# Two-layer kernel on one core: where the splits of four matrices are done ahead of the first layer, and the order of work at the change of layers

## The chip, the core and the metric

The kernel runs on one core of one Trainium2 chip. Its engines work side by side, each through an instruction list of its own: TensorE (PE, with its weight loads as PEld), VectorE (DVE), ScalarE (ACT), GpSimd (POOL) and SyncE (SP, which only issues transfers). They wait for each other through semaphores. The metric is device time in microseconds (us) of one execution, the median of the runs shown.

## The reference

A batch of 2048 tokens of 512 numbers goes through two layers. In the first, each token belongs to one of four experts by its id (25000 ids in four equal parts, the last open-ended), and one matrix of 512 x 512, `ctx_2048[e]`, is gate, up and down projection at once. In the second, each token goes to two of eight experts, each a gated network of inner width 64 with a low-rank side branch.

```python
x = x + _L0_xattn_ref(_layernorm(x, axis=-1), itok_BxS_13_99985, ctx_2048, ctx_2048, ctx_2048)
x = x + _L0_ffn_ref(_layernorm(x, axis=-1), L0_ffn_G, L0_ffn_gate_w, L0_ffn_up_w, L0_ffn_down_w, L0_ffn_lora_A, L0_ffn_lora_B)
...
    g = jax.nn.silu(jnp.einsum('bsd,fd->bsf', hidden_states, Wg[e]))
    u = jnp.einsum('bsd,fd->bsf', hidden_states, Wu[e])
    y = jnp.einsum('bsf,df->bsd', g * u, Wd[e])
    out = jnp.where((expert_ids == e)[..., None], y, out)
...
    scores = jax.nn.softmax(jnp.einsum('bsh,he->bse', x, G), axis=-1)
    value, indices = jax.lax.top_k(scores, TOPK)
    gated = gate * up
    out = jnp.einsum('bsef,bse,ehf->bsh', gated, w, down_w)
    lr = jnp.einsum('bsh,erh->bser', x, lora_A)
    out = out + LORA_SCALE * jnp.einsum('bser,bse,ehr->bsh', lr, w, lora_B)
```

## The kernel before

**Numbers in two parts.** Matrix products run on 32-bit numbers split into a rounded part (`..._hi`) and the rest (`..._lo`). One logical product is three passes: high times high, high times low, low times high. ACT makes the rounded part of a matrix; DVE or POOL subtracts it from the whole to get the rest (`split_ctx`). Each of the four matrices of the first layer is subtracted in two halves of 128 x 1024.

**Ahead of the first layer.** The ids are sorted on chip into `STEPS` = 19 tiles of 128 tokens, each tile of one expert. By the order of the tiles, step 0 uses matrix 0, step 1 matrix 1, steps 2 and 3 matrix 2, the rest matrix 3. POOL gathers the token rows of a step (`gather`, L384) and takes the reciprocal root for the normalisation (`inverse_deviation`, L391). SP loads the four matrices, the last only when the first gather has landed. DVE takes the statistics of a step (`statistics`, L748 to L754) and normalises (`normalise`, L762). PE does `WARM` = 40 spare products of 128 columns (L1115) whose result nobody reads, then turns step 0 (`turn_x`, L1123).

**The first layer.** PE takes a step's tile through `l1_first` (L1223 to L1228), then turns its activation (`turn_act`, L1129), then does `l1_second`. DVE's loop, in order, holds at pass k: `residual(k - 2)` (L785) and its statistics, `lo_act(k - 1)`, `statistics(k + 3)` with `normalise(k + 2)` inside it, `l1_gate(k)` (L777, which makes the activation that `turn_act` turns), `lo_x(k + 1)`. So `turn_act(1)` stands behind `normalise(3)`, which waits for POOL's reciprocal root of step 3.

**Towards the second layer.** Each finished tile is routed: softmax numerator, top two of eight (`choose`, L799 on), a place in the list of its expert (`owners`, `places`, L861). Tiles go in five batches: (0, 4), (4, 8), (8, 13), (13, 16), (16, 19). POOL scatters a batch's rows into two tables in memory, `rows_a` and `rows_b` (`scatter`, L408: one indirect transfer per tile and table). In POOL's loop over k, an `inverse_deviation2` (L397) stands ahead of the scatters of the same pass.

**The second layer.** 44 pairs of a tile and an expert, in two phases of 22. A pair is turned on PE (`tx`, L1266), split on ACT and DVE (`hi2`, L561 and `lo2`, L947), multiplied (`up`, L1280 and L1287), gated, turned (`ta`, L1298), and multiplied down (`down`, L1315 to L1318); DVE scales the result by its gate and in the first phase adds the row itself (`pair_finish`, L983); POOL stores it (`store`, L436). Pairs 0 to 6 need only tiles that batches ahead of the last surely fill, so they start early (`EARLY`); pair 7 and all later ones need the complete list, made by `last_list` and `last_listed` (L908 to L937) after the last batch's places are known.

**What sets the order.** Every engine's list is written out by hand. Between step 18 and pair 7 the pairs 0 to 6 are woven by hand with the routing of tiles 17 and 18 and the making of the last list.

Of the kernel before, what the change touches and what calls it, by code (L numbers as in the profile page):

```python
# [14 lines left out]
P = 128  # L15
# [45 lines left out]


# [25 lines left out]
WARM = 40  # L88


def build(nc, x, token_ids, ctx_t, w_up, w_route, w_down, out):
    rows_a, rows_b = (nc.dram_tensor(n, [XROWS, ROW], F32, kind="Internal").ap() for n in ("rows_a", "rows_b"))

    with ExitStack() as stack:
# [50 lines left out]
        neg_mean2, var_eps2, rstd2 = (sb(n, [P, STEPS]) for n in ("neg_mean2", "var_eps2", "rstd2"))  # L145
        neg_half, neg_one, table_warm = sb("neg_half", [P, 1]), sb("neg_one", [P, 1]), sb("table_warm", [P, 1])
# [69 lines left out]
        def x2T_of(t):  # L216
# [13 lines left out]
        ctx_hi_ready, ctx_lo_half_ready, ctx_lo_ready = (  # L230
            sem(n) for n in ("ctx_hi_ready", "ctx_lo_half_ready", "ctx_lo_ready"))
# [31 lines left out]
        o_ready, pair_done = sem("o_ready"), sem("pair_done")  # L263
        stored = [sem(f"stored{i}") for i in range(ORING)]
# [103 lines left out]
        def _(pool):  # L368
# [5 lines left out]
            nc.gpsimd.memset(fill_a[:, 0:DEST], 0.0)  # L374
# [38 lines left out]
            def split_ctx(e, half, ready):  # L413
                pool.wait_ge(ctx_hi_ready, e + 1)
                lo, whole, hi = ctx_half(e, half)
                nc.gpsimd.tensor_tensor(lo, whole, hi.bitcast(F32), ALU.subtract).then_inc(ready, 1)
# [5 lines left out]

            def store(s):

                if s < PHASE:
                    pool.wait_ge(pair_done, s + 1)
                else:
                    pool.wait_ge(evicted, s - PHASE + 1)
# [30 lines left out]

            def scatters(k):  # L460
                for b, (t0, t1) in enumerate(BATCHES[:3]):
                    if b == 2 and k in (t1 + 4, t1 + 5):
                        for t in range(t0, t1):
                            scatter(t, k - t1 - 4)
# [16 lines left out]
            before_last, last = (range(*BATCHES[b]) for b in (LAST - 1, LAST))  # L481
            for t in before_last:
                scatter(t, 0)
            for t in before_last[:-1]:
                scatter(t, 1)
            inverse_deviation2(LAST)
            scatter(before_last[-1], 1)
            for t in last:
                scatter(t, 0)
            for s in range(PAIRS):  # L490
                store(s)
                if 1 <= s < 1 + len(last):
                    scatter(last[s - 1], 1)
# [4 lines left out]
        def _(sc):  # L498
# [81 lines left out]

            def evict(s):
# [20 lines left out]
            for e in range(E1 - 1):  # L602
                split_ctx_hi(e)
            hi_x(0)
            split_ctx_hi(E1 - 1)
# [21 lines left out]
            centre(STEPS - 2)  # L627
            hi2(1)
            copy_b(0)
            copy_x2T(STEPS - 2)  # L630
            centre(STEPS - 1)
            copy_x2T(STEPS - 1)
            gate_silu(0)
            copy_logits(STEPS - 2)
            hi2(2)
            copy_b(1)
            ah2(0)
            copy_logits(STEPS - 1)
            gate_silu(1)
            put_stats(LAST)  # L640
            hi2(3)
            copy_b(2)
            route_exp(LAST)
            ah2(1)
            gate_silu(2)
            hi2(4)
            for i in range(3, 5):
                pair_iteration(i)
            for i in range(5, 7):
                copy_b(i)  # L650
                ah2(i - 1)
                gate_silu(i)
# [6 lines left out]
        def _(dve):  # L659
# [66 lines left out]
            def split_ctx(e, half):  # L726
# [705 lines left out]
```

## Time and profile before

| what | value |
|---|---|
| median of 3 runs | 312.31 us (311.23 to 312.39) |
| profiled execution | 310.1 us |
| its span, first to last instruction | 308.3 us |
| mean granted TensorE clock in it | 0.933 of full speed |
| busy share of the span | PE 86%, PEld 74%, DVE 74%, ACT 49%, POOL 53% |
| MATMUL instructions | 1653 |

The profiled execution is 2.2 us below the median, and its span 1.8 us below its own time. Shares are means over stages: the kernel has a head, a first layer of 19 steps, a change of layers, a second layer of 44 pairs and a tail, and each has a limit of its own.

### The profile page before, as it was taken

How to read it: one execution, taken by the hardware profiler on the slowest of the kernel's cores; microseconds unless marked ns; L12 is line 12 of the kernel's file. 1: busy time of each engine (PE TensorE's matmuls, PEld its weight loads, DVE VectorE, ACT ScalarE, POOL GpSimd, SP SyncE). 2: the span in 40 equal slices, each digit the busy share in tenths (PEclk: the TensorE clock that was granted, in tenths of full speed). 3: DMA queues.
4: the chain of work that ended last, by engine and by line, in shares of the span. 5: the costliest groups of instructions: out<-in, count | busy, mean ns of one | idle time of the engine just before them, and what ended most of it. 6: DMA issues, size and time to landing. Idle time of an engine off the chain costs nothing. (4 is left out here: it accounts for less than half of the span.)

```text
span 308.3 us, 6154 instructions
## 1 busy us (share of the span) xinstructions
PE 266.6 (86%) x1653; PEld 229.4 (74%) x1653; DVE 227.5 (74%) x701; ACT 151.5 (49%) x375; POOL 163.0 (53%) x159
## 2 busy tenths in 40 slices
PE   0668999999999999999996899577999999999910
PEld 0646788888788888888884788466899999999800
DVE  8686858669988898888855859665999976667600
ACT  3533434444444454444534254324566678888810
POOL 3669314533378837862178540752353537777760
PEclk9968999999999999999996895969999999999965
DMA  7563999511033103410036661368877758998830
GB/s 270 201 214 84 330 266 357 196 34 37 9 139 115 56 26 143 158 68 2 0 137 200 215 202 41 114 181 263 258 213 184 232 139 153 238 220 116 105 48 0
DMA packets 23279, 45.97 MB, mean 149 GB/s; under 512 B 4540, under 2 KB 8636, under 8 KB 22656
## 3 DMA queue, kind: packets, MB, share of 16 engines
q1 hardware_dynamic: 13760, 23.74, 26.2%
q0 software_dynamic: 9488, 21.84, 26.1%
q8 instruction: 16, 0.26, 0.4%
q14 instruction: 15, 0.12, 0.1%
HBM read 24.49 MB, written 25.80 MB: 163 GB/s over the span
## 5 line engine op out<-in xcount | busy, mean ns | idle before, releaser
L436 POOL DMA_INDIRECT out<-pair_out,dest_now x37 | 48.9, 1323 | 32.0 <-DVE pair_out L983 12.3
L513 ACT ACTIVATE aT_hi<-p_aT 128x512 fp32r<-128x512 f32 x19 | 11.3, 597 | 56.8 <-PE p_aT L1129 45.5
L1223 PE MATMUL p_y<-ctx_hi,aT_hi 128*128 x76 | 32.6, 429 | 1.0 <-DVE rec L785 1.0
L1223 PE MATMUL p_h<-ctx_hi,xT_hi 128*128 x72 | 29.9, 415 | 1.4 <-ACT xT_hi L509 1.4
L1224 PE MATMUL p_y<-ctx_lo,aT_hi 128*128 x76 | 30.9, 406 | 0.0
L384 POOL DMA_INDIRECT xin<-x,gather_row x19 | 20.1, 1057 | 18.1 <-DVE rec L785 14.0
L408 POOL DMA_INDIRECT rows_a<-rec,dest x19 | 18.9, 996 | 18.1 <-DVE dest L861 10.3
L1224 PE MATMUL p_h<-ctx_lo,xT_hi 128*128 x72 | 28.4, 394 | 0.0
L391 POOL TENSOR_TENSOR rstd<-var_eps,neg_half 128x1 f32<-128x1 f32 x19 | 12.7, 668 | 25.3 <-DVE var_eps L754 25.2
L1315 PE MATMUL p_y<-down_hi,aT_hi 80*128 x44 | 22.1, 502 | 0.0
L408 POOL DMA_INDIRECT rows_b<-rec,dest x19 | 18.7, 982 | 5.6 <-issue 5.6
L1228 PE MATMUL p_y<-ctx_hi,aT_lo 128*128 x76 | 21.3, 402 | 0.0
L1151 PEld LDWEIGHTS p_rt<-route_w,x2T 128*128 128x128 f32 x144 | 18.8, 191 | 1.5
L785 DVE TENSOR_TENSOR rec<-p_y,xin 128x512 f32<-128x512 f32 x19 | 13.1, 689 | 9.2 <-PE p_y L1228 9.2
L1228 PE MATMUL p_h<-ctx_hi,xT_lo 128*128 x72 | 19.8, 396 | 0.0
L524 ACT ACTIVATE rec<-rec,neg_mean 128x512 f32<-128x512 f32 x19 | 13.8, 724 | 11.8 <-DVE var_eps L794 11.4
L574 ACT ACTIVATE gate<-t 128x64 f32<-128x64 f32 x44 | 11.3, 257 | 16.8 <-DVE t L965 15.9
L947 DVE TENSOR_TENSOR xT_odd<-p_a,xT_odd 128x512 fp32r<-128x512 f32 x22 | 15.1, 685 | 5.7 <-issue 4.1
L1280 PE MATMUL p_x2T<-up_w,xT_odd 128*128 x88 | 17.6, 323 | 1.5 <-issue 1.5
L520 ACT ACTIVATE act<-p_h 128x512 f32<-128x512 f32 x18 | 10.7, 594 | 15.9 <-PE p_h L1228 15.9
L1316 PE MATMUL p_y<-down_lo,aT_hi 80*128 x44 | 17.9, 407 | 0.0
L1318 PE MATMUL p_y<-down_hi,aT_lo 80*128 x44 | 17.8, 406 | 0.0
(281 smaller groups left out, 787.3 us busy)
## 6 DMA issues: line engine op xcount, KB each, us to landing
whole<-ctx_t SPq DMA_DIRECT2D x4, 1024.0 KB, 6.0
pair_x_late<-rows_b SPq DMA_DIRECT2D x13, 258.0 KB
pair_x_early<-rows_a SPq DMA_DIRECT2D x10, 258.0 KB
whole<-w_up SPq DMA_DIRECT2D x4, 576.0 KB, 6.7
rows_a<-pair_x_early SPq DMA_DIRECT2D x8, 258.0 KB
rows_b<-pair_x_early SPq DMA_DIRECT2D x8, 258.0 KB
pair_x_late<-rows_a SPq DMA_DIRECT2D x8, 258.0 KB
pair_x_early<-rows_b SPq DMA_DIRECT2D x7, 258.0 KB
```

Source lines behind the costliest of these rows:

```text
L384: nc.gpsimd.indirect_dma_start(out=xin[:, r % XRING, :], out_offset=None, in_=x, in_offset=bass.IndirectOffsetOnAxis(ap=gather_row[:, r:r ...
L408: nc.gpsimd.indirect_dma_start(out=rows, out_offset=bass.IndirectOffsetOnAxis(ap=dest[:, t, m:m + 1], axis=0), in_=rec[:, rec_slot(t), col ...
L436: nc.gpsimd.indirect_dma_start(out=out, out_offset=bass.IndirectOffsetOnAxis(ap=rows, axis=0), in_=pair_out[:, s % ORING, :], in_offset=No ...
L947: nc.vector.tensor_tensor(x_lo(s), p_x[s % 2][:], x_hi(s).bitcast(F32), ALU.subtract).then_inc(lo2_ready, 1)
L1151: last = nc.tensor.matmul(p_rt[:, c:c + E2], x2T_of(t)[:, blk(i)], route_w[:, i * E2:(i + 1) * E2], start=(i == 0), stop=(i == KB - 1))
L1223: nc.tensor.matmul(to, hi(i), w_hi(i), start=(i == 0), stop=False)
L1224: nc.tensor.matmul(to, hi(i), w_lo(i), start=False, stop=False)
L1228: last = nc.tensor.matmul(to, lo(i), w_hi(i), start=False, stop=(i == blocks - 1))
L1280: nc.tensor.matmul(to[:, 0:2 * UP], x_hi(s)[:, blk(i)], up_w[:, bass.ds(e + i * E2, 1), :, :].rearrange("p a v f -> p (a v f)"), start=(i ...
L1315: nc.tensor.matmul(to, aT_hi[0:DK, cols], w[0], start=True, stop=False)
L1316: nc.tensor.matmul(to, aT_hi[0:DK, cols], w[1], start=False, stop=False)
L1318: nc.tensor.matmul(to, aT_lo[0:DK, cols], w[0], start=False, stop=True).then_inc(o_ready, 1)
```

## The change

It has a part ahead of the first layer and a part at the change of layers.

Ahead of the first layer, `WARM` goes from 40 to 92. Each engine takes whole matrices: DVE splits matrices 0 and 1, POOL matrices 2 and 3 (before: POOL one half of matrix 0 and both of matrix 3, DVE the rest). DVE's small constants come first, and DVE's first split waits for a mark that POOL writes behind its first gather. The fourth matrix is loaded without waiting for that gather.

At the change of layers, POOL scatters ahead of `inverse_deviation2` in a pass; the last two `rows_b` scatters of tiles 8 to 12 move behind the next batch's. On all engines the routing of tiles 17 and 18 and the last list stand earlier among pairs 0 to 6. The results of pairs 0 to 3 are scaled on ACT (`evict_early`) and get their rows added on POOL (`add_rows`) rather than both on DVE. PE does 26 more spare products in three places (`hold`). The last batch's `rows_b` scatters move from behind stores 1 to 3 to behind stores 7 to 9.

```diff
-WARM = 40
+WARM = 92
...
             for e in range(E1):
-                if e == E1 - 1:
-                    sp.wait_ge(x_landed[0], 16)
                 sp.dma_start(ctx_whole[:, e * CTX:(e + 1) * CTX], ctx_t[:, e, :]).then_inc(ctx_landed[e], 16)
...
+            def add_rows(s):
+                pool.wait_ge(early_evicted, s + 1)
+                nc.gpsimd.tensor_tensor(pair_out[:, s, :], pair_out[:, s, :], pair_x_of(s), ALU.add).then_inc(early_added, 1)
...
             gather(0)
+            nc.gpsimd.memset(issue_mark[:], 0.0).then_inc(gather_issued, 1)
             gather(1)
-            split_ctx(0, 1, ctx_lo_half_ready)
             for r in range(2):
                 inverse_deviation(r)
                 gather(r + 2)
+            split_ctx(2)
             inverse_deviation(2)
             gather(4)
+            split_ctx(3)
             gather(5)
-            pool.wait_ge(ctx_lo_ready, 2 * E1 - 3)
-            for half in range(2):
-                split_ctx(E1 - 1, half, ctx_lo_ready)
...
                     inverse_deviation(k + 3)
+                scatters(k)
                 for b, (t0, t1) in enumerate(BATCHES):
                     if k == t1 + 1:
                         inverse_deviation2(b)
-                scatters(k)
...
             for s in range(PAIRS):
+                if s < EVICTED:
+                    add_rows(s)
                 store(s)
-                if 1 <= s < 1 + len(last):
-                    scatter(last[s - 1], 1)
+                if EARLY <= s < EARLY + len(last):
+                    scatter(last[s - EARLY], 1)
...
+            def evict_early(s):
+                sc.wait_ge(o_ready, s + 1)
+                nc.scalar.activation(pair_out[:, s, :], p_o[s % 2][:], ACT.Copy,
+                                     scale=pair_meta(s, GATE)).then_inc(early_evicted, 1)
...
-            split_ctx(0, 0)
-            split_ctx(1, 0)
+            constants()
+            dve.wait_ge(gather_issued, 1)
+            split_ctx(0)
             statistics(0)
-            statistics(1, between=0)
-            split_ctx(1, 1)
+            normalise(0)
+            statistics(1)
             lo_x(0)
             normalise(1)
-            split_ctx(2, 0)
+            split_ctx(1)
             statistics(2)
-            split_ctx(2, 1)
-            constants()
...
+            def hold(n, bank):
+
+                for _ in range(n):
+                    nc.tensor.matmul(bank[:, 0:P], ones[:], below[:], start=True, stop=True)
...
+            total(LAST)
+            rank(LAST)
             up(2)
+            pe.wait_ge(x1_ready, STEPS)
+            hold(10, p_o[0])
             down(0)
             ta(1)
             tx(4)
-            total(LAST)
-            rank(LAST)
             up(3)
             down(1)
             ta(2)
             tx(5)
+            pe.wait_ge(early_evicted, 1)
+            hold(6, p_o[0])
+            turn_list(2)
             up(4)
...
+            pe.wait_ge(lo2_ready, 6)
+            hold(10, p_x[1])
+            tx(7)
```

**POOL ahead of the first layer.** Its list from the sorting's last product on, before; `xin` are gathers, `ctx_lo` split halves, `rstd` reciprocal roots:

```order
L443 TENSOR_TENSOR rec<-rec 128x16x19
L384 DMA xin<-x,gather_row 128x512 x2
L416 TENSOR_TENSOR ctx_lo<-whole,ctx_hi 128x1024
L391 TENSOR_TENSOR rstd<-var_eps,neg_half 128x1
L384 DMA xin<-x,gather_row 128x512
L391 TENSOR_TENSOR rstd<-var_eps,neg_half 128x1
L384 DMA xin<-x,gather_row 128x512
L391 TENSOR_TENSOR rstd<-var_eps,neg_half 128x1
L384 DMA xin<-x,gather_row 128x512 x2
L416 TENSOR_TENSOR ctx_lo<-whole,ctx_hi 128x1024 x2
L391 TENSOR_TENSOR rstd<-var_eps,neg_half 128x1 x2
```

and of the change:

```order
L453 TENSOR_TENSOR rec<-rec 128x16x19
L386 DMA xin<-x,gather_row 128x512
L458 MEMSET issue_mark 128x1
...
L393 TENSOR_TENSOR rstd<-var_eps,neg_half 128x1
L386 DMA xin<-x,gather_row 128x512
L419 TENSOR_TENSOR ctx_lo<-whole,ctx_hi 128x1024 x2
L393 TENSOR_TENSOR rstd<-var_eps,neg_half 128x1
L386 DMA xin<-x,gather_row 128x512
L419 TENSOR_TENSOR ctx_lo<-whole,ctx_hi 128x1024 x2
L386 DMA xin<-x,gather_row 128x512
L393 TENSOR_TENSOR rstd<-var_eps,neg_half 128x1 x2
```

Ahead of the third root (step 2) there now stand two halves where none stood, and ahead of the fourth (step 3) two as before, with a gather behind them; the half between the second gather and the first root is gone.

**POOL at the end of the first layer.** From the roots of tiles 13 to 15 (`128x3`) on, before; `rows_a` and `rows_b` are scatters, `down_lo` splits of the second layer's weights, `out` stores:

```order
L397 TENSOR_TENSOR rstd<-var_eps,neg_half 128x3
L408 DMA rows_a<-rec,dest 15360x516 x5
L421 TENSOR_TENSOR down_lo<-whole,down_hi 80x512
L408 DMA rows_b<-rec,dest 15360x516 x5
L421 TENSOR_TENSOR down_lo<-whole,down_hi 80x512
L408 DMA rows_a<-rec,dest 15360x516 x3
L408 DMA rows_b<-rec,dest 15360x516 x2
L397 TENSOR_TENSOR rstd<-var_eps,neg_half 128x3
L408 DMA rows_b<-rec,dest 15360x516
L408 DMA rows_a<-rec,dest 15360x516 x3
L436 DMA out<-pair_out,pair_x_early 2048x512 x2
L408 DMA rows_b<-rec,dest 15360x516
```

and of the change:

```order
L410 DMA rows_a<-rec,dest 15360x516 x5
L399 TENSOR_TENSOR rstd<-var_eps,neg_half 128x3
L425 TENSOR_TENSOR down_lo<-whole,down_hi 80x512
L410 DMA rows_b<-rec,dest 15360x516 x3
L425 TENSOR_TENSOR down_lo<-whole,down_hi 80x512
L410 DMA rows_a<-rec,dest 15360x516 x3
L410 DMA rows_b<-rec,dest 15360x516 x2
L399 TENSOR_TENSOR rstd<-var_eps,neg_half 128x3
L410 DMA rows_b<-rec,dest 15360x516 x3
L410 DMA rows_a<-rec,dest 15360x516 x3
L429 TENSOR_TENSOR pair_out<-pair_out,pair_x_early 128x512
L446 DMA out<-pair_out,pair_x_early 2048x512
```

The five `rows_a` scatters come ahead of the roots, the five `rows_b` scatters behind them become three, and additions stand ahead of the first stores.

**DVE from the choice for tile 18 to its places.** `top` begins a choice, `dest` are the places; `t`, `aT_lo` and `xT` are steps of pairs. Before:

```order
L799 MAX top<-logits 128x8
L800 MAX_INDEX top_at<-top,logits 128x8
L970 TENSOR_TENSOR t<-t,gate 128x64
...
L947 TENSOR_TENSOR xT_odd<-p_a,xT_odd 128x512
L965 SCALAR_TENSOR_TENSOR t<-p_h,pair_x_early,up_b 128x144
...
L976 TENSOR_TENSOR aT_lo<-p_aT,aT_hi 80x128
L970 TENSOR_TENSOR t<-t,gate 128x64
...
L861 TENSOR_TENSOR dest<-dest_f,nowhere 128x6
L947 TENSOR_TENSOR xT_lo<-p_xT,xT_hi 128x512
L983 SCALAR_TENSOR_TENSOR pair_out<-p_y,pair_x_early 128x512
```

and of the change:

```order
L832 MAX top<-logits 128x8
L833 MAX_INDEX top_at<-top,logits 128x8
L840 TENSOR_TENSOR low_high<-top_at 128x3
...
L859 TENSOR_TENSOR z<-z,rstd 128x24
L980 TENSOR_TENSOR xT_lo<-p_xT,xT_hi 128x512
L865 SCALAR_TENSOR_TENSOR z_rest<-z,z_silu 128x24
...
L894 TENSOR_TENSOR dest<-dest_f,nowhere 128x6
L998 SCALAR_TENSOR_TENSOR t<-p_x2T,pair_x_early,up_b 128x144
```

Five steps of pairs stood inside the chain from the last choice to the places; one stands there now, and the finishing of pair 0 behind the places is gone from DVE.

## Rows read from the trace of the kernel before

**Rows 1.** Windows: us, PE busy (instructions), granted clock, DMA share, GB/s.

```profile
18.00:25.00 7.00, 6.10 (x18) 0.51 0.38 135
33.34:41.08 7.74, 7.74 (x44) 1.00 1.13 320
165.00:171.00 6.00, 5.46 (x24) 0.50 0.94 269
210.00:292.00 82.00, 80.84 (x581) 1.00 0.83 192
```

**Rows 2.** Timeline of POOL ahead of step 1: start, us, instruction, idle before.

```profile
10.21 2.19 POOL L384 DMA_INDIRECT xin<-x,gather_row  x1 [2.13 <-DVE gather_row L721]
...
17.84 1.48 POOL L391 TENSOR_TENSOR rstd<-var_eps,neg_half 128x1 f32<-128x1 f32 x1
19.52 0.98 POOL L384 DMA_INDIRECT xin<-x,gather_row  x1 [0.19 <-issue]
...
26.49 4.76 POOL L416 TENSOR_TENSOR ctx_lo<-whole,ctx_hi 128x1024 fp32r<-128x1024 f32 x2
31.21 0.56 POOL L391 TENSOR_TENSOR rstd<-var_eps,neg_half 128x1 f32<-128x1 f32 x1
```

**Rows 3.** Timeline of DVE ahead of step 1.

```profile
10.14 2.35 DVE L729 TENSOR_TENSOR ctx_lo<-whole,ctx_hi 128x1024 fp32r<-128x1024 f32 x2
14.77 0.69 DVE L748 BATCH_NORM_STATS2 bn<-xin 128x6 f32<-128x512 f32 x1 [2.28 <-DMA xin<-x,gather_row]
...
17.68 1.22 DVE L729 TENSOR_TENSOR ctx_lo<-whole,ctx_hi 128x1024 fp32r<-128x1024 f32 x1
...
31.87 0.55 DVE L762 TENSOR_SCALAR xn<-xin,mean_var,rstd 128x512 f32<-128x512 f32 x1 [0.75 <-DVE bn L748]
```

**Rows 4.** Timeline of PE: spare products, step 0's transposes, `turn_act(1)`.

```profile
9.48 4.43 PE L1115 MATMUL p_y<-below,ones 128*128 128x128 f16 x40
17.54 0.67 PE L1123 MATMUL p_xT<-ident,xn 128*128 128x128 f32 x4 [3.62 <-DVE xn L762]
...
33.34 0.66 PE L1129 MATMUL p_aT<-ident,act 128*128 128x128 f32 x4
```

**Rows 5.** Timeline of POOL and DVE at 70 us, and the same DVE line later.

```profile
70.03 1.43 POOL L421 TENSOR_TENSOR up_w<-whole,up_w 128x576 fp32r<-128x576 f32 x1 [1.59 <-ACT up_w L557]
70.10 1.37 DVE L807 TENSOR_TENSOR low_high<-top_at 128x4 f32<-128x4 uint32 x1
...
165.61 0.20 DVE L807 TENSOR_TENSOR low_high<-top_at 128x3 f32<-128x3 uint32 x1
```

**Rows 6.** Timeline at the end of the first layer, rows of four engines.

```profile
152.07 0.38 DVE L849 TENSOR_TENSOR rec<-gate_sel,z_sum_inv 128x3 f32<-128x3 f32 x4
...
154.32 0.86 POOL L397 TENSOR_TENSOR rstd<-var_eps,neg_half 128x3 f32<-128x3 f32 x1 [3.19 <-DVE var_eps L794]
155.35 1.04 POOL L408 DMA_INDIRECT rows_a<-rec,dest  x1 [0.17 <-issue]
...
159.36 0.66 PE L1129 MATMUL p_aT<-ident,act 128*128 128x128 f32 x4
...
162.60 0.60 ACT L513 ACTIVATE aT_hi<-p_aT 128x512 fp32r<-128x512 f32 x1 [5.63 <-remote]
...
165.44 0.90 PE L1139 MATMUL p_x2T<-ident,rec 128*128 128x128 f32 x3 [2.62 <-ACT rec L524]
```

**Rows 7.** Timeline from the end of the first layer to pair 7, DVE and PE.

```profile
178.02 0.69 DVE L785 TENSOR_TENSOR rec<-p_y,xin 128x512 f32<-128x512 f32 x1 [0.61 <-PE p_y L1228]
...
191.44 0.17 DVE L861 TENSOR_TENSOR dest<-dest_f,nowhere 128x6 uint32<-128x6 f32 x1
...
197.25 0.18 PE L1196 MATMUL p_rt<-ident,at_step 22*1 22x22 f32 x1 [0.92 <-issue]
...
201.18 0.18 DVE L935 CAST listed<-p_rt 1x30 int32<-1x30 f32 x1 [3.51 <-remote]
...
210.31 0.80 PE L1280 MATMUL p_x2T<-up_w,xT_odd 128*128 x4 [1.52 <-issue]
```

More of the change, by code:

```diff
@@ L411, in scatter, with split_ctx @@
                 ).then_inc(done[rec_slot(t)], 16)
-            def split_ctx(e, half, ready):
+            def split_ctx(e):
                 pool.wait_ge(ctx_hi_ready, e + 1)
-                lo, whole, hi = ctx_half(e, half)
-                nc.gpsimd.tensor_tensor(lo, whole, hi.bitcast(F32), ALU.subtract).then_inc(ready, 1)
+                for half in range(2):
+                    lo, whole, hi = ctx_half(e, half)
+                    last = nc.gpsimd.tensor_tensor(lo, whole, hi.bitcast(F32), ALU.subtract)
+                last.then_inc(ctx_lo_pool, 1)
             def split_lo(n):
@@ L600, in pair_iteration @@
                     evict(i - 2)
-            for e in range(E1 - 1):
+            for e in range(E1):
                 split_ctx_hi(e)
             hi_x(0)
-            split_ctx_hi(E1 - 1)
             for k in range(STEPS):
@@ L627, in _ @@
             centre(STEPS - 2)
+            copy_x2T(STEPS - 2)
             hi2(1)
+            centre(STEPS - 1)
             copy_b(0)
-            copy_x2T(STEPS - 2)
-            centre(STEPS - 1)
+            copy_logits(STEPS - 2)
             copy_x2T(STEPS - 1)
             gate_silu(0)
-            copy_logits(STEPS - 2)
             hi2(2)
+            copy_logits(STEPS - 1)
+            put_stats(LAST)
             copy_b(1)
             ah2(0)
-            copy_logits(STEPS - 1)
-            gate_silu(1)
-            put_stats(LAST)
+            route_exp(LAST)
             hi2(3)
             copy_b(2)
-            route_exp(LAST)
+            gate_silu(1)
             ah2(1)
+            evict_early(0)
             gate_silu(2)
             hi2(4)
[L647 to L652, printed above, removed]
+            copy_b(3)
+            ah2(2)
+            evict_early(1)
+            gate_silu(3)
+            hi2(5)
+            copy_b(4)
+            evict_early(2)
+            ah2(3)
+            gate_silu(4)
+            hi2(6)
+            copy_b(5)
+            ah2(4)
+            evict_early(3)
+            gate_silu(5)
+            copy_b(6)
+            ah2(5)
+            gate_silu(6)
             hi2(7)
@@ L724, in _, with split_ctx @@
                                     ALU.add).then_inc(rows_ready, 1)
-            def split_ctx(e, half):
+            def split_ctx(e):
                 dve.wait_ge(ctx_hi_ready, e + 1)
-                lo, whole, hi = ctx_half(e, half)
-                nc.vector.tensor_tensor(lo, whole, hi.bitcast(F32), ALU.subtract).then_inc(ctx_lo_ready, 1)
+                for half in range(2):
+                    lo, whole, hi = ctx_half(e, half)
+                    last = nc.vector.tensor_tensor(lo, whole, hi.bitcast(F32), ALU.subtract)
+                last.then_inc(ctx_lo_dve, 1 if e == 0 else 3)
             def constants():
@@ L999, in pair_iteration @@
                         take_dest(group)
-            split_ctx(0, 0)
-            split_ctx(1, 0)
+            constants()
+            dve.wait_ge(gather_issued, 1)
+            split_ctx(0)
             statistics(0)
-            statistics(1, between=0)
-            split_ctx(1, 1)
+            normalise(0)
+            statistics(1)
             lo_x(0)
             normalise(1)
-            split_ctx(2, 0)
+            split_ctx(1)
             statistics(2)
-            split_ctx(2, 1)
-            constants()
-            for k in range(STEPS):
+            l1_gate(0)
+            lo_x(1)
+            normalise(2)
+            statistics(3)
+            for k in range(1, STEPS):
                 if k >= 2:
```

98 lines of the change are left out of this document (53 added, 45 removed).

## Prediction

> **What bounds the kernel now.** I read the stages first, as windows with PE's busy time and granted clock. From 33.34 us, when PE turns the activation of step 1, a step takes 7.74 us and PE is busy for 7.74 of them at clock 1.00; from 210 us, when pair 7 begins, PE is busy for 80.84 of 82.00 us [rows 1]. In both stretches PE is the limit, so whatever moves their first instruction moves the end by as much. What is left to gain or lose lies in three places: the head up to 33.34, the end of the first layer, and the weave up to 210.31. For each I read the timeline engine by engine.
>
> In the head the reader is to see what releases step 1. `turn_act(1)` at 33.34 stands on DVE behind `normalise(3)` at 31.87, and that starts 0.10 us after POOL's fourth reciprocal root, which ends at 31.21 + 0.56 = 31.77 [rows 2 to 4]. POOL's list is the chain here, and 1.57 us lie between its root and PE.
>
> At the end of the first layer the reader is to see a result that arrives late. PE's transposes `p_aT` end at 160.02, but ACT reads them at 162.60, with "remote" as the releaser; PE then stands idle for 2.62 us until 165.44 [rows 6]. The clock in the window behind that is 0.50 [rows 1]. In that time POOL issues scatters, one after the other from 155.35 on. The same shows later: the list that PE turns at 197.25 is read by DVE at 201.18, after 3.51 us of waiting for "remote" [rows 7], again behind a run of POOL's transfers.
>
> **The change part by part: the head.** *Gather 0.* It took 2.19 us beside DVE's split, another gather takes 0.98 [rows 2, 3]. The new mark makes DVE wait for it, so POOL's list runs 1.2 us ahead: the gather of step 3, which ended at 20.50, ends at 19.3. DVE's constants cost nothing, since DVE waits for the mark anyway; without that wait they would add some tenths to the first split, which step 0 reads only after its transposes.
>
> *Splits without a collision.* From 19.3, POOL does two halves (4.76), the root of step 2 (0.56), a gather (0.98 and 0.19 of issue), two halves (4.76), a gather (1.17), the root of step 3 (0.56): it ends at 32.3. Gaps like the 0.19, two more of them, put it at 32.7, that is 0.9 us later than 31.77 [rows 2], and the shift of `turn_act(1)` is +0.9.
>
> *Splits with a collision.* DVE comes to matrix 1 about 2 us after step 0's transposes, at 19.6, so its 2.35 us [rows 3] meet POOL's first pair of halves, which starts at 19.3. No row has two long splits side by side. The nearest rows bound it: the subtraction of two tables in SBUF on DVE, 0.20 us alone, took 1.37 us and ended with POOL's 1.43 [rows 5], and POOL's root, 0.56 alone, took 1.48 beside a DVE half of 1.22 [rows 2, 3]. One waits for the other's end. If all of it runs in turn, POOL's chain gets at least DVE's 2.35 more; where DVE finishes last, the statistics of step 2 follow (0.69 for the first of three operations [rows 3], by my estimate 1.1 in all), and only then the root: +3.5. So the collision is worth 0 to 3.5. I take 3.0, since all three rows show waiting in turn. The Trainium skill, SBUF — State Buffer, section Who interferes with whom, says that a DVE instruction with two SBUF inputs contends with a GpSimd instruction that reads SBUF, and that the loser fully blocks. By that rule the two splits are serial and the change works against itself; the rows on short operations agree, and no run here shows it for long ones.
>
> *Clock.* PE has nothing to do between the end of `l1_second(0)`, which follows the root of step 2 by some 3 us, and `turn_act(1)`: about 6 us. It fell to 0.51 after 3.62 us of waiting at 17.54 and to 0.50 after 2.62 us at 165.44, and stayed there for six to seven us [rows 1, 4, 6]. At the start of a stretch that PE limits, six us at half clock cost up to 3.0; if the clock stays up they cost 0. I take 2.1, nearer to the upper end because the wait is longer than both.
>
> *Spare products.* 40 took 4.43 us, 0.111 each [rows 4]. At that rate 92 end at 19.7; if they go at twice the rate after some six us, at 17.5, which is when step 0 begins now (17.54). I take 17.5. Step 0 then runs at full clock and may save 3 of the some 6 us in which it ran at 0.51 [rows 1]. I count this as nothing: step 1's activation waits on POOL's root of step 3, whatever step 0 does. The early load of the fourth matrix feeds the split that POOL does last. It may slow the landing of the first gather, 2.37 us behind its end now (12.40 to 14.77 [rows 2, 3]); I take nothing, since the gather itself comes 1.2 us earlier, and as a bound that it eats these 1.2.
>
> Head: 0.9 + 3.0 + 2.1 = +6.0, bounds +0.9 and 0.9 + 3.5 + 3.0 + 1.2 = +8.6.
>
> **The end of the first layer.** POOL no longer waits for the variance of tiles 13 to 15 ahead of the scatters. The gates are ready at 152.45, so the run begins at 152.6 instead of 155.35, 2.7 us earlier [rows 6]. If results of PE are late at the end of such a run, the late stretch moves from about 160 to 162.6 to about 157 to 160, and `p_aT` arrives when it is made. That takes away 2.58 us of lateness, then the idle 2.62, which is the same time seen from PE, and the low clock behind it: 5.46 busy us at half clock [rows 1] lose 2.7. Together 5.3; nothing is gained if another result falls into the moved stretch. I take -5.0, nearer the upper bound because the next result that someone waits for stands about 7 us from this one. The root that now stands behind the scatters ends some 4 us later, at 160, and its reader (the softmax of tiles 13 to 15) comes only at 166. The two `rows_b` scatters that are put off to the next pass are read by pairs much later.
>
> **The weave.** Let T be the end of `l1_second(18)`, 178.0. Now the places of the last batch stand at T + 13.4, the list is turned at T + 19.2 and read at T + 23.2, and pair 7 begins at T + 32.3 [rows 7]. In DVE's new order four of five pair steps leave the chain to the places, and with the finishing of pair 0 behind it I put the gain at 2. The late reading (3.5) goes too if the run of transfers is broken: three scatters are now followed by an addition, a store, an addition, a store. Against this stand 16 of the 26 spare products ahead of the list's transposes (16 x 0.111 = 1.8 if PE is needed there, 0 if it waits anyway) and four additions on POOL of half a split's 2.38 each, 1.2, in the way of DVE's work between two SBUF tables. I take 1.5 for both. ACT gets four operations of 0.60 [rows 6]; it waits at both places named above, and the cover is that wait. Sum: -2 - 3.5 + 1.5 = -4.0; bounds -5.5 and, when the lateness stays and all spare products (2.9) are in the way, -2 + 2.9 = +1.
>
> **Sum.** +6.0 - 5.0 - 4.0 = -3.0 on the profiled 310.1, so 307.1. The median of the runs shown is 2.2 above the profiled time; I carry that over: 309.3. A measurement of this kernel tells about 0.5%, 1.6 us, from no change.
>
> **The rivals.** *The head costs little.* The halves run side by side, or DVE's come so that POOL never waits, and PE's clock stays up: +0.9 - 5.0 - 4.0 = -8.1, 304.2. The root that took 1.48 beside a split speaks against it.
>
> *The balance is even.* Head as forecast, but in the weave the spare products and additions eat the gain to -1: about 0, 312.3. For it: pair 7 needs a transfer and two more transposes behind the list, which nothing shortens.
>
> *Slower: the late stretch moves along.* The run of five scatters still stands among PE's results, only 2.7 us earlier, and the result that ACT or DVE then waits for is another one. The second term falls from -5.0 to 0: +6.0 - 4.0 = +2.0, 314.3, and 316.9 with the head at its upper bound. It decides from the point where that term is under 0.4, with the other two as forecast. For it: the pattern shows behind two runs of POOL's transfers at different places. Against it: the next wait is a good way off.
>
> *The change keeps the clock but nothing follows.* The spare products end after step 0 is ready (19.7 instead of 17.5), step 0 starts 2.2 us late and is still hidden by POOL. That changes neither sum nor sign, so it has no chance of its own.
>
> **How the numbers follow.** Forecast (305.5 to 310.7) 0.40, cheap head 0.15, even 0.18, slower 0.27. Faster by over 0.5% is 0.55. The likeliest gives 309.3; its own range is 305.5 to 310.7. The range for 8 in 10 runs from 302.5, half of the cheap head's cases, to 316.0, past most of the slower rival's cases, whose end is 316.9.
>
> **What would show it.** In the profile of the changed kernel: POOL's first pair of halves longer than 4.76 or DVE's longer than 2.35, and `turn_act(1)` at 37 to 39 with clock 0.5 behind it (34 would be the cheap head); POOL's five scatters from 152.6 plus the head's shift, ACT's `aT_hi` without "remote", and no window of 0.5 there; pair 7 at T + 28. The prediction is wrong if a "remote" wait of over 2 us appears at another place ahead of step 18, or if step 1 no longer waits for POOL's fourth root.

## The result, and the profile after

The changed kernel takes 320.1 us (median of 10 runs, 317.4 to 322.6), the kernel before 312.4 in the same runs. The ratio is 1.0243, 95% interval 1.0211 to 1.0276: slower by 7.7 us, where the forecast was 309.3 and the range ended at 316.0. The profiled execution of the changed kernel took 322.0 with a span of 320.3, so it shows 12 us of difference to the span of before; it lies 1.9 above its median, while that of before lay 2.3 below. Some 4 of the 12 us are this spread, and the parts below are parts of the 12.

Landmarks of the two traces show where the 12 us arise:

| landmark | before | after | shift |
|---|---|---|---|
| `turn_act(1)` | 33.34 | 38.37 | +5.0 |
| result of step 15 on DVE | 152.37 | 157.88 | +5.5 |
| result of step 18 on DVE | 178.02 | 180.29 | +2.3 |
| pair 7 begins | 210.31 | 214.50 | +4.2 |
| store of pair 9 | 223.70 | 228.55 | +4.9 |
| store of pair 13 | 232.43 | 244.06 | +11.6 |
| last store | 297.38 | 309.34 | +12.0 |

So the head costs 5.0, the end of the first layer gives back 3.2, the weave costs 1.9 and a place between pairs 9 and 13, of which the prediction says nothing, costs 6.8.

Windows of PE in the changed kernel, columns as in [rows 1]:

```profile
24.00:30.00 6.00, 3.96 (x11) 0.59 0.00 0
38.37:46.14 7.77, 7.77 (x44) 1.00 0.98 297
...
186.00:192.00 6.00, 6.00 (x39) 0.50 0.55 180
200.00:208.00 8.00, 6.75 (x29) 0.50 0.55 164
230.00:240.00 10.00, 8.81 (x33) 0.50 0.55 149
```

A step of the first layer still takes 7.77 us at clock 1.00, from `turn_act(1)` on. Three stretches at 0.50 follow. The first two have their like in the kernel before (0.53 from 185 to 191 and from 201.7 to 206). The last, in the middle of the pairs, has none: PE was busy for all of the 7.60 us from 223.40 to 231.00 there.

The timeline of POOL, DVE and PE in the head, which answers to [rows 2 to 4]:

```profile
9.48 7.85 PE L1150 MATMUL p_y<-below,ones 128*128 128x128 f16 x92
...
19.05 5.46 DVE L795 TENSOR_SCALAR xn<-xin,mean_var,rstd 128x512 f32<-128x512 f32 x1
19.55 4.67 POOL L419 TENSOR_TENSOR ctx_lo<-whole,ctx_hi 128x1024 fp32r<-128x1024 f32 x2
24.43 2.35 DVE L761 TENSOR_TENSOR ctx_lo<-whole,ctx_hi 128x1024 fp32r<-128x1024 f32 x2
...
27.87 0.56 POOL L393 TENSOR_TENSOR rstd<-var_eps,neg_half 128x1 f32<-128x1 f32 x1 [3.65 <-DVE var_eps L787]
...
29.28 5.37 DVE L795 TENSOR_SCALAR xn<-xin,mean_var,rstd 128x512 f32<-128x512 f32 x1
29.64 4.71 POOL L419 TENSOR_TENSOR ctx_lo<-whole,ctx_hi 128x1024 fp32r<-128x1024 f32 x2
...
35.73 0.56 POOL L393 TENSOR_TENSOR rstd<-var_eps,neg_half 128x1 f32<-128x1 f32 x1 [0.25 <-DVE var_eps L787]
...
36.89 0.55 DVE L795 TENSOR_SCALAR xn<-xin,mean_var,rstd 128x512 f32<-128x512 f32 x1
...
37.06 1.09 PE L1263 MATMUL p_y<-ctx_hi,aT_lo 128*128 x4
38.37 0.66 PE L1164 MATMUL p_aT<-ident,act 128*128 128x128 f32 x4 [0.21 <-DVE act L810]
```

The normalisation, 0.55 us in [rows 3], takes 5.46 and 5.37 us, and each time ends 0.3 us after POOL's second half. The splits don't meet here: DVE's starts when POOL's is through. POOL then waits 3.65 us for the variance of step 2, which stands on DVE behind the held normalisation and that split. The root of step 3 ends at 36.29 instead of 31.77. PE's last work of step 0 (L1263) ends at 38.15, and PE waits 0.21 us for step 1. In the kernel before, that work ended at 33.30, just ahead of `turn_act(1)` at 33.34:

```profile
32.21 1.09 PE L1228 MATMUL p_y<-ctx_hi,aT_lo 128*128 x4
```

The timeline at the end of the first layer, which answers to [rows 6]:

```profile
158.83 1.03 POOL L410 DMA_INDIRECT rows_a<-rec,dest  x1 [2.18 <-DVE rec L882]
...
164.88 0.66 PE L1164 MATMUL p_aT<-ident,act 128*128 128x128 f32 x4
...
166.21 0.60 ACT L528 ACTIVATE aT_hi<-p_aT 128x512 fp32r<-128x512 f32 x1 [3.73 <-PE p_aT L1164]
...
169.04 0.65 PE L1174 MATMUL p_x2T<-ident,rec 128*128 128x128 f32 x4 [0.71 <-ACT rec L539]
```

The transposes end at 165.54 and are read 0.67 us later instead of 2.58; PE waits 0.71 instead of 2.62, and no window here shows a low clock.

The timeline of the weave, which answers to [rows 7]:

```profile
192.19 0.17 DVE L894 TENSOR_TENSOR dest<-dest_f,nowhere 128x6 uint32<-128x6 f32 x1
...
196.04 2.00 DVE L946 SCALAR_TENSOR_TENSOR rises<-n_tiles,to_next 128x14 f32<-128x14 int32 x1
...
196.71 1.29 POOL L429 TENSOR_TENSOR pair_out<-pair_out,pair_x_early 128x512 f32<-128x512 f32 x1
...
199.27 1.86 DVE L956 TENSOR_TENSOR row_of<-rows_at,limit_at 128x2 f32<-128x2 f32 x1
199.82 1.27 POOL L429 TENSOR_TENSOR pair_out<-pair_out,pair_x_early 128x512 f32<-128x512 f32 x1
...
201.18 0.19 PE L1231 MATMUL p_rt<-ident,at_step 22*1 22x22 f32 x1 [3.98 <-DVE row_of L956]
...
202.12 0.17 DVE L968 CAST listed<-p_rt 1x30 int32<-1x30 f32 x1
...
214.50 0.78 PE L1317 MATMUL p_x2T<-up_w,xT_odd 128*128 x4
```

The list is read as soon as it is turned, so the 3.51 us of "remote" are gone. But two operations of the list, of 14 and 2 numbers per partition, take 2.00 and 1.86 us, each until one of POOL's additions ends. PE waits 3.98 us, until the second is through, and goes on at 0.50. In the kernel before PE had waited as long at this place, there behind the late list, and had gone on as slowly:

```profile
201.72 0.43 PE L1298 MATMUL p_aT<-ident,t 128*80 128x128 f32 x1 [4.22 <-DVE t L970]
```

```profile
201.70:206.00 4.30, 4.28 (x15) 0.53 0.53 132
```

So one wait took the place of another.

The timeline of the pairs 9 to 13:

```profile
223.42 0.97 POOL L446 DMA_INDIRECT out<-pair_out,dest_now  x1 [1.19 <-DVE pair_out L1016]
...
229.16 0.60 ACT L576 ACTIVATE xT_odd<-p_a 128x512 fp32r<-128x512 f32 x1 [3.29 <-PE p_xT L1303]
229.83 0.97 POOL L410 DMA_INDIRECT rows_b<-rec,dest  x1 [0.30 <-issue]
229.90 1.32 PE L1317 MATMUL p_x2T<-up_w,xT_odd 128*128 x4 [1.75 <-issue]
...
232.15 0.38 ACT L582 ACTIVATE up_b<-p_h,pair_x_late 128x144 f32<-128x144 f32 x1 [2.39 <-remote]
...
234.93 0.97 POOL L446 DMA_INDIRECT out<-pair_out,dest_now  x1 [4.13 <-DVE pair_out L1016]
```

Three stores and the three moved `rows_b` scatters alternate from 223.42 to 230.80, one every 1.28 us. At their end ACT waits 3.29 and 2.39 us for results of PE: the late stretch of [rows 6], now in work that PE limits.

### The profile page after: what moved, and what is told of

It reads as the page before. It is cut to its first block and busy times, and to the rows that moved or that the text cites. A ratio compares the mean times of both kernels' runs of the same rounds, so it can differ in the third digit from the quotient of the medians.

```text
span 320.3 us, 6311 instructions
## 1 busy us (share of the span) xinstructions
PE 276.1 (86%) x1731; PEld 237.3 (74%) x1731; DVE 241.7 (75%) x696; ACT 153.7 (48%) x379; POOL 168.7 (53%) x165
## 5 line engine op out<-in xcount | busy, mean ns | idle before, releaser
L1258 PE MATMUL p_y<-ctx_hi,aT_hi 128*128 x76 | 31.6, 416 | 1.9 <-DVE rec L818 1.9
L1258 PE MATMUL p_h<-ctx_hi,xT_hi 128*128 x72 | 30.9, 429 | 1.4 <-ACT xT_hi L524 1.4
L1259 PE MATMUL p_y<-ctx_lo,aT_hi 128*128 x76 | 30.0, 395 | 0.0
L1259 PE MATMUL p_h<-ctx_lo,xT_hi 128*128 x72 | 29.1, 404 | 0.0
L393 POOL TENSOR_TENSOR rstd<-var_eps,neg_half 128x1 f32<-128x1 f32 x19 | 10.9, 572 | 29.8 <-DVE var_eps L787 29.8
L795 DVE TENSOR_SCALAR xn<-xin,mean_var,rstd 128x512 f32<-128x512 f32 x19 | 25.1, 1320 | 1.3 <-POOL rstd L393 0.7
L539 ACT ACTIVATE rec<-rec,neg_mean 128x512 f32<-128x512 f32 x19 | 13.8, 724 | 14.7 <-DVE var_eps L827 11.6
L1263 PE MATMUL p_y<-ctx_hi,aT_lo 128*128 x76 | 20.8, 395 | 0.0
L1317 PE MATMUL p_x2T<-up_w,xT_odd 128*128 x88 | 18.8, 339 | 1.7 <-issue 1.7
L1263 PE MATMUL p_h<-ctx_hi,xT_lo 128*128 x72 | 19.8, 397 | 0.0
L980 DVE TENSOR_TENSOR xT_lo<-p_xT,xT_hi 128x512 fp32r<-128x512 f32 x22 | 15.1, 686 | 5.5 <-ACT xT_hi L576 4.5
L1317 PE MATMUL p_h<-up_w,xT_hi 128*128 x88 | 18.9, 340 | 0.1
```

What stands on the lines that cost most here:

```text
L539: nc.scalar.activation(record(t), record(t), ACT.Identity, bias=neg_mean2[:, t:t + 1]).then_inc(xc_ready, 1)
L795: nc.vector.tensor_scalar(xn[:, parity, :], xin[:, r % XRING, :], mean_var[:, parity, 0:1], rstd[:, parity:parity + 1], ALU.subtract, ALU. ...
L980: nc.vector.tensor_tensor(x_lo(s), p_x[s % 2][:], x_hi(s).bitcast(F32), ALU.subtract).then_inc(lo2_ready, 1)
L1258: nc.tensor.matmul(to, hi(i), w_hi(i), start=(i == 0), stop=False)
L1259: nc.tensor.matmul(to, hi(i), w_lo(i), start=False, stop=False)
L1263: last = nc.tensor.matmul(to, lo(i), w_hi(i), start=False, stop=(i == blocks - 1))
```

## The experiments

They ran in four groups, a to d, then e, f, h, i, then g, j, k, l, then m to p. The kernel before, run beside each, took 311.9, 312.2, 308.7 and 308.9 us. Each group ran on another chip. So ratios are to the kernel before of the same group, and across groups I compare changed kernels only, with care.

**a. The changed kernel with the head of before.** Edit: all of the head undone, as `WARM`, the order of splits, and the load.

> The changed kernel with the head of the kernel before; the change of layers stays changed. Theory (DVE's normalisation of steps 1 and 2 stood 4.8 us longer each beside POOL's pair of split halves, and turn_act(1) came 5.0 us later for it): turn_act(1) back at 33.3, normalisations 0.55 us, 315 us. Rival (the late step 1 is made good further on, the loss sits at the change of layers alone): 320.

Measured: 314.6, ratio 1.0101 (1.0025 to 1.0177). `turn_act(1)` at 33.31, normalisations 0.55. The head's 5 us are gone; what is left of the change still costs 2.8.

**b. The head alone.**

```diff
-WARM = 40
+WARM = 92
...
+            split_ctx(2)
             inverse_deviation(2)
             gather(4)
+            split_ctx(3)
             gather(5)
```

> The kernel before with the changed head alone. Theory: two normalisations of over 5 us, turn_act(1) at 38.4, the clock of the first layer stays 1.00, 317.5 us, that is 5 slower than before. Rival (what the record forecast: clock falls too): 318.5 to 320 with a window of 0.5 behind turn_act(1).

Measured: 317.0, ratio 1.0171 (1.0115 to 1.0226), `turn_act(1)` at 38.24 and no low clock behind it. The timeline of its head:

```profile
19.30 7.37 DVE L729 TENSOR_TENSOR ctx_lo<-whole,ctx_hi 128x1024 fp32r<-128x1024 f32 x2
19.75 4.70 POOL L416 TENSOR_TENSOR ctx_lo<-whole,ctx_hi 128x1024 fp32r<-128x1024 f32 x2
...
28.80 5.72 DVE L763 TENSOR_SCALAR xn<-xin,mean_var,rstd 128x512 f32<-128x512 f32 x1
29.53 4.69 POOL L416 TENSOR_TENSOR ctx_lo<-whole,ctx_hi 128x1024 fp32r<-128x1024 f32 x2
```

Here DVE reached its own split ahead of POOL's and it was the split that was held: 7.37 us instead of 2.35, with POOL's at its usual 4.70. Only the second normalisation was held. Either way step 1 came 4.9 to 5.0 late. The theory's time and place hold, its detail (two normalisations) doesn't.

**c. The moved scatters spread.**

```diff
-                if EARLY <= s < EARLY + len(last):
-                    scatter(last[s - EARLY], 1)
+                if s in (8, 10, 12):
+                    scatter(last[(s - 8) // 2], 1)
```

> The changed kernel with the last batch's three rows_b scatters behind stores 8, 10 and 12 instead of 7, 8 and 9, so that no six transfers of POOL stand one behind the other. Theory (a run of six transfers holds PE's results back by 3 us twice and the clock falls): no remote wait in the pairs, no window of 0.5 at 230 to 240, 313 us. Rival (each scatter costs by itself, or pair 13 waits for its load): 319 to 320.

Measured: 317.95 with runs from 314.0 to 319.4, ratio 1.015 (1.0071 to 1.0229): too wide to tell between the theory's 313 and the rival's 319 to 320. Its trace is of the longest of the four executions and settles nothing.

**d. The additions on DVE, behind the last list.**

```diff
-                if s < EVICTED:
-                    add_rows(s)
                 store(s)
...
             lo2(5)
+            add_rows(0)
             combine(4)
```

> The changed kernel with the rows of pairs 0 to 3 added on DVE behind the last list instead of on POOL. Theory (POOL's two additions hold two small DVE operations of the list by 1.8 and 1.7 us, PE waits 4 us and its clock falls): the two operations at 0.2 us, list turned 3.5 us earlier, pair 7 earlier by 3 to 6, 315 us. Rival (pair 7 waits for the pairs ahead of it at the low clock, whatever the list does): within 1 us of 320.

Measured: 314.5, ratio 1.0086 (1.005 to 1.0123). The timeline of its weave:

```profile
196.62 0.17 DVE L940 SCALAR_TENSOR_TENSOR rises<-n_tiles,to_next 128x14 f32<-128x14 int32 x1
...
198.01 0.16 DVE L950 TENSOR_TENSOR row_of<-rows_at,limit_at 128x2 f32<-128x2 f32 x1
198.23 0.18 PE L1233 MATMUL p_rt<-ident,at_step 22*1 22x22 f32 x1 [0.62 <-DVE row_of L950]
...
209.75 0.78 PE L1319 MATMUL p_x2T<-up_w,xT_odd 128*128 x4
```

The two operations are back at 0.17 and 0.16, and pair 7 begins 4.75 us earlier than in the changed kernel, 6.0 earlier against the result of step 18. The theory holds. From store 9 to store 13 it still takes 15.0 us (15.5 in the changed kernel, 8.7 before).

**e. As d, with the scatters behind stores 0 to 2.** Edit: `if s < len(last): scatter(last[s], 1)`.

> The changed kernel with the additions of pairs 0 to 3 on DVE (as in the run above) and the last batch's rows_b scatters behind stores 0 to 2, where PE doesn't limit yet, instead of 7 to 9. Theory (six transfers of POOL in a row in the middle of the pairs cost 6 us): no remote wait and no window of 0.5 between pairs 10 and 14, 308.5 against 314.5 with the additions alone. Rival (the scatters cost as much in the weave, by holding the list or pair 7): 313 to 315.

Measured: 313.9, ratio 1.0055 (1.0014 to 1.0095), 0.6 below d of the other group: the theory's 308.5 does not come. Its place was right: e differs from d in nothing but the place of these three scatters, and from store 9 to store 13 it takes 8.7 us instead of 15.0. One row of its timeline shows where the loss went:

```profile
215.10 0.38 ACT L576 ACTIVATE up_b<-p_h,pair_x_late 128x144 f32<-128x144 f32 x1 [3.83 <-remote]
```

POOL had issued nine transfers from 200.74 to 213.74, since the stores wait for the additions and then come in a bunch. The late result moved with them to the first late pairs.

**f. The head of before, the weave as in e, scatters first in pass 17 only.**

> The kernel before's head; of the change the order of the weave, with the additions on DVE, rows_b behind stores 0 to 2, and the scatters ahead of the roots in pass 17 alone. Theory (three separate losses, each undone, leave the change's gains of some 3 at the end of the first layer and 4 in the weave): 304 to 306. Rival (the weave's gain is not there without the additions on POOL either): 309 to 312.

Measured: 310.3, ratio 0.992 (0.9888 to 0.9953); the rival's time. In its trace DVE and ACT wait 2.1 and 3.1 us for PE's results until 205.4, within eight transfers in a row from 198.20 on.

**h. 92 spare products alone.** Edit: the line of `WARM`.

> The kernel before with 92 spare products instead of 40, nothing else. Theory on record: step 0 starts as before and runs at full clock, but step 1 waits for POOL's root of step 3, so 312 (no change). Rival (step 0 some 3 us shorter lets step 1 come earlier): 309 to 310.

Measured: 312.7, ratio 1.0008 (0.9966 to 1.005): no change, as predicted. Its PE waits at `turn_act(1)`:

```profile
34.01 1.03 PE L1129 MATMUL p_aT<-ident,act 128*128 128x128 f32 x4 [1.88 <-DVE act L777]
```

**i. POOL's order at the end of the first layer alone.**

```diff
+                scatters(k)
                 for b, (t0, t1) in enumerate(BATCHES):
                     if k == t1 + 1:
                         inverse_deviation2(b)
-                scatters(k)
```

> The kernel before with POOL's order at the end of the first layer alone: scatters ahead of the roots in every pass, three rows_b scatters in pass 18 and two later. Theory (read from the two traces): 3.2 gained behind step 15, 1.05 lost at step 9 by the roots that come later there, 310. Rival (what the record took): no late result at all and no low clock, 307.

Measured: 308.9, ratio 0.9906 (0.9874 to 0.9939), 3.3 faster. The timeline, as [rows 6]:

```profile
160.06 0.66 PE L1133 MATMUL p_aT<-ident,act 128*128 128x128 f32 x4
...
161.40 0.60 ACT L517 ACTIVATE aT_hi<-p_aT 128x512 fp32r<-128x512 f32 x1 [3.73 <-PE p_aT L1133]
...
164.24 0.66 PE L1143 MATMUL p_x2T<-ident,rec 128*128 128x128 f32 x4 [0.73 <-ACT rec L528]
```

0.68 late, a wait of 0.73, as in the changed kernel. The gain is between the two expectations.

**j. Tiny POOL writes around the moved scatters** of the changed kernel (a `memset` of 128 x 1 ahead of and behind each).

> The changed kernel with a tiny POOL write (128 x 1) ahead of and behind each of the last batch's three rows_b scatters, so that no transfer of POOL follows another without an operation between them there. Theory A (the run of transfers in POOL's list is what holds PE's results back, and an operation between them ends it): no remote wait in the pairs, store 13 earlier by 6, 314. Theory B (six transfers in 8 us are too many, whatever stands between them): 319 to 321.

Measured: 320.2, ratio 1.0377 (1.0341 to 1.0412). Theory A falls. No wait in its trace is called remote, but that is a matter of the name:

```profile
227.97 0.60 ACT L580 ACTIVATE xT_odd<-p_a 128x512 fp32r<-128x512 f32 x1 [3.20 <-PE p_xT L1307]
...
230.92 0.38 ACT L586 ACTIVATE up_b<-p_h,pair_x_late 128x144 f32<-128x144 f32 x1 [2.35 <-PE p_x2T L1328]
```

The two waits of 3.29 and 2.39 us are still there, and from store 9 to store 13 it takes 15.0 us, against 15.5 in the changed kernel and 8.7 before.

**g. The changed kernel without the 26 spare products.**

> The changed kernel without the 26 spare products of the weave. Theory (they end before PE is needed, and keep no clock up, since the trace shows 0.5 at 186 to 192 and at 200 to 208 with them): 320, no change within 1.5. Rival (they keep the clock up for the products behind them): 322 to 324.

Measured: 318.7, ratio 1.0313 (1.0279 to 1.0347), 1.5 below j in the same group, which has the tiny writes besides. They help nothing.

**k. As i with pass 17 only, and the root of step 3 ahead of matrix 3's split.**

> The kernel before with POOL's new order at the end of the first layer (scatters ahead of the roots in pass 17 alone) and in the head the root of step 3 ahead of matrix 3's split, whose second half stands behind the root of step 4. Theory (step 1's turn waits for POOL's root of step 3 alone): turn_act(1) near 31.4 instead of 33.4 and 306.5, 2 less than with the order alone. Rival (a normalisation is then held by a half of the split, and step 1 or 2 comes as late): 308.5.

Measured: 307.2, ratio 0.995 (0.9925 to 0.9974), no better than p below. The timeline:

```profile
26.39 0.56 POOL L391 TENSOR_TENSOR rstd<-var_eps,neg_half 128x1 f32<-128x1 f32 x1 [0.63 <-DVE var_eps L763]
...
30.53 0.69 DVE L781 TENSOR_TENSOR aT_lo<-p_aT,aT_hi 128x512 fp32r<-128x512 f32 x1 [2.64 <-ACT aT_hi L522]
...
31.86 0.55 DVE L771 TENSOR_SCALAR xn<-xin,mean_var,rstd 128x512 f32<-128x512 f32 x1
...
32.92 1.09 PE L1237 MATMUL p_y<-ctx_hi,aT_lo 128*128 x4
33.84 0.60 PE L1138 MATMUL p_aT<-ident,act 128*128 128x128 f32 x4
```

The root ends at 26.95, 4.8 us earlier, and the normalisation starts at 31.86 as before (31.87 [rows 3]). DVE now comes to it behind `lo_act(0)`, for which it waited 2.64 us until step 0's activation was turned and rounded, at 30.51. PE has no wait at `turn_act(1)`: it goes there straight from its work of step 0, as it did in the kernel before (33.30 and 33.34). So the root was only one of the conditions that ended together there. Both the theory and the rival (a held normalisation) fall.

**l. As f with the tiny writes.**

> The combination (head of before, weave of the change with additions on DVE, rows_b behind stores 0 to 2, scatters first in pass 17) with the tiny POOL writes around each of those rows_b scatters. Theory A (a run of transfers without an operation between them): no remote wait at 205, pair 7 five us earlier, 305. Theory B (their number in the time): 310, as without the writes.

Measured: 308.9, ratio 1.0002 (0.9972 to 1.0033). ACT still waits 3.74 us for a remote result, now at 210.08. A falls again.

**m. As d, with `rows_b` directly behind `rows_a`.** Edit: both scatters of the last batch in one loop ahead of the stores.

> The changed kernel with the additions on DVE and the last batch's rows_b scatters directly behind its rows_a scatters, ahead of all stores. Theory (a run of five or more transfers of POOL holds PE's results back wherever it stands, and costs what PE loses there): the late result falls at 197 to 200, where PE waits for the list, and nothing is late in the pairs; 309 to 310, against 314.5 with the scatters behind stores 7 to 9. Rival (it costs as much ahead of the list): 313 to 315.

Measured: 312.0, ratio 1.0102 (1.0045 to 1.016). The pairs run undisturbed; the list is turned at 197.18 and read at 200.88, so the late result stands there now. In time it lies between theory and rival. Against j, 8.2 us less, for additions and scatters together.

**n. As m, with the head of before and pass 17 only. o. As n without the spare products. p. As i, in pass 17 only.**

> The same, with the kernel before's head and the scatters first in pass 17 alone. By the terms measured so far: 5 less than the run above, 304 to 306. Rival (the weave's order gains nothing that stays): 308 to 309, as with POOL's order at the end of the first layer alone.

> The run above without the weave's 26 spare products. Theory (they cost up to 1.5): 1 less than the run above. Rival (they keep the clock up): 2 more.

> The kernel before with POOL's new order at the end of the first layer alone, the scatters ahead of the roots in pass 17 only. Theory (the order in the other passes cost 1 at step 9 and is now left): 308, 4 less than before. Rival (the loss at step 9 is made good anyway): 309.

Measured: 307.0, 307.2 and 307.4; ratios 0.9946 (0.9916 to 0.9976), 0.995 (0.9921 to 0.9979) and 0.995 (0.9922 to 0.9977). The three can't be told apart. They lie some 0.5% below the kernel before, and what is in all three is POOL's order in pass 17: the new weave, even with the additions on DVE and `rows_b` out of the pairs, adds nothing that can be measured. Two rows from n:

```profile
192.88 0.18 PE L1232 MATMUL p_rt<-ident,at_step 22*1 22x22 f32 x1 [0.59 <-issue]
...
196.84 0.18 DVE L963 CAST listed<-p_rt 1x30 int32<-1x30 f32 x1 [2.95 <-remote]
```

The list is read 3.7 us after its last product, as in the kernel before (201.18).

## Why the prediction was wrong

**The head, +6.0: right in sign, 1.0 too large.** Measured +5.0 in the trace and 5.1 between b and the kernel before. Of its terms, the splits without a collision and the collision itself (0.9 and 3.0) came out at 4.5 together: the root of step 3 ends at 36.29 instead of 31.77. POOL's wait of 3.65 us is the collision, a little above its upper bound of 3.5. Experiment b shows the serial splits (7.37 for 2.35) to which the rows on short operations had pointed. In the changed kernel the same time goes another way: POOL's first pair of halves holds the normalisation of step 1, and DVE's split starts that much later. That an operation with one table as input would be held too I had not seen; the second hold, of step 2's normalisation, costs little, since the root behind it waits only 0.25. From the root to `turn_act(1)` it takes 2.08 instead of 1.57, since DVE comes to the normalisation of step 3 only 0.60 us after the root's end. So one of the prediction's signs of being wrong, that step 1 no longer waits for that root, did show, by half a microsecond. The clock's 2.1 did not come: from 38.37 on it stands at 1.00. That term was misread: `l1_second(0)` does not end some 3 us behind the root of step 2. In the kernel before it ended 9.3 us behind it (24.04 and 33.30) and led straight into `turn_act(1)`, and it does so here, with 0.21 us between. That the head came within 1.0 is in part luck: this term, 2.1 too large, stood against others that were 1.1 too small.

The Trainium skill, SBUF — State Buffer, section Who interferes with whom, has the loser blocked until the winner ends, as here. Its rule that whoever issues first wins fits the root of 1.48 us in the kernel before, which began 0.16 us behind DVE's half [rows 2, 3]. It does not fit the holds: DVE's split in b began 0.45 us ahead of POOL's and the normalisations of the changed kernel 0.50 and 0.36 ahead, and POOL's pairs ran at their usual 4.7. In each of these cases POOL was still issuing a gather when DVE's operation began; whether that decides is not shown.

**Spare products, 0: right.** h shows no change: the time saved in step 0 became a wait at `turn_act(1)`, 1.88 us. They ended at 17.33, near the 17.5 predicted.

**The end of the first layer, -5.0: right in direction, too large.** -3.2 in the trace, -3.3 in i against the kernel before of its group. The late stretch moved as described, but 0.7 us of lateness and a wait of as much stayed. Two sizes were off. Against the result of step 15 the run of scatters begins 2.0 us earlier (0.95 behind it instead of 2.98), not 2.7. And the late results come 1.1 to 1.2 us after the run's last transfer has ended (161.54 and 162.60 before, 164.99 and 166.21 after), so the run must end sooner than I reckoned. In the last group nearly the same order, in pass 17 alone, is worth 1.5 (p), so the size depends on more than the order, and on what stays open.

**The weave, -4.0: this step failed.** The mechanism for the gain was there in part, and d shows pair 7 at 209.75, 28.2 behind the result of step 18 (181.58), as predicted (T + 28). Two of its terms were wrong. The additions on POOL were put at 1.5 together with the spare products; d shows that they cost 5 to 6 us, since the first two hold an operation of the list by 1.8 and 1.7 and PE waits for it. That wait stands where PE had waited for the late list before, with the same low clock behind it, so the 3.5 that was to be gained there was spent at once. And the last batch's `rows_b` scatters, moved from behind stores 1 to 3 to behind stores 7 to 9, had no term at all: they lengthen POOL's run of transfers at a place where PE limits, and 6.8 us are lost there in the trace. That they are the cause is shown by d and e: with them out of these pairs 6.3 us are back, but only 0.6 in the median, because the late result then falls into the first late pairs. I had used that very pattern as the rival "the late stretch moves along", but for the scatters of tiles 8 to 12 only, and had not carried the diff's second move through the same rule. With the additions on DVE and the scatters ahead of the stores (n against p) the weave gains nothing: the run of transfers behind the last places makes the list late again. No run here has the weave without such a run of transfers, so what its order is worth by itself is not shown.

So the sum in the trace was +5.0 - 3.2 + 1.9 + 6.8 = +10.5 against +6.0 - 5.0 - 4.0; the rest of the 12 are 0.5 in the first layer's steps, 0.7 between pair 7 and store 9, and 0.3 behind store 13. In medians, within one group, a costs 2.8 and b 5.1, together 7.9 against the 7.7 of the whole change. The slower rival (314.3 to 316.9) had the sign and the pattern, but at another place.

**Open.** That PE's results come late toward the end of five or more transfers of POOL about 1.3 us apart is borne out by their moving with the transfers (before, after, e, f, m, n). That an operation between them doesn't end it is shown by j and l. One thing is common to these late results: the last of them is read 1.0 to 1.6 us after the run's last transfer has ended.

| trace | last transfer ends | result read |
|---|---|---|
| before, first layer | 161.54 | 162.60 |
| before, list | 199.81 | 201.18 |
| changed, first layer | 164.99 | 166.21 |
| changed, pairs | 230.80 | 232.15 |
| e | 213.74 | 215.10 |
| f | 208.27 | 209.89 |
| l | 208.86 | 210.08 |
| m | 199.66 | 200.88 |
| n | 195.55 | 196.84 |

Not every run does it: in the kernel before, runs of five ended at 179.49 and 209.26, and ACT read at 179.12 and 209.58 results that were 0.5 and 1.2 us old. The amount of traffic is not the reason: from 223.40 to 231.00 the DMA share was 0.67 in the changed kernel and 0.70 in the kernel before, where PE had no wait. What makes the results late is not shown. The profile models the ends of PE's work, so it may be the work that ends late or its signal that comes late. Nor is it shown why the kernel before differs by 3 us between the groups, which ran on different chips, while kernels like the changed one (j) stay at 320.

## What to carry to other kernels

Ahead of giving work to GpSimd, list what VectorE does in SBUF in the same microseconds: two long operations on one side can hold an operation between SBUF tables on the other until both are through, also a small one that the next engine waits for. Not all are held: in the kernel before, DVE's statistics took their usual 0.68 us at 30.44, beside POOL's halves of 26.49 to 31.25. When one move in a diff is judged by a pattern (here a run of transfers), apply the pattern to every other move in it, above all to those into a stage that is full. And an early release is worth only the distance to the next condition: in k a root that came 4.8 us earlier gained nothing, because DVE and PE were still at the work of step 0.

## What was not expected of the hardware

A DVE operation that began 0.36 to 0.73 us ahead of POOL's was still held until both of POOL's back-to-back halves were through (5.46, 5.37 and 5.72 us for 0.55; 7.37 for 2.35). Toward the end of most runs of five to nine transfers issued by POOL about 1.3 us apart, other engines got results of PE 0.7 to 6.1 us after they were made, the last of them 1.0 to 1.6 us after the run's last transfer had ended.
